# One shared PSUM bank for projections and turns, three banks for column scores, and value products joined in pairs

## Chip, core and metric

The kernel runs on one core of one Trainium2 chip. The metric is the device time of an execution in microseconds. Before the change three runs gave 1703.53 (the median), 1699.69 and 1707.5.

## What is computed

Four layers are added to x (16 batches, 512 tokens, 128 channels, float32), each on the layer norm of x: causal softmax attention, a mixture of experts, linear attention with positive features, and the same mixture of experts again. The change touches only the softmax attention, 16 heads of 8 channels:

```
qkv = einsum('btc,oc->bto', layernorm(x), W) + b
q, k, v = split(qkv, 3), each reshaped to (B, 16 heads, T, 8)
att = einsum('bhtd,bhsd->bhts', q, k) / sqrt(8)
att = softmax(where(causal, att, -inf), axis=-1)
y = einsum('bhts,bhsd->bhtd', att, v)
x = x + y
```

## The kernel before

`emit_softmax_attention` works on units: a unit is half a batch's heads (8 of 16), so there are 32. A unit takes four steps, a step handles two heads, and so 128 steps `s` from 0 to 127 carry the column scores. Each engine runs its own program over the same `s`, from -19 on (`run`); `falls(i, s, every, offset, count)` says whether a piece of work falls on this step. The order within an engine is thus written out by hand, and semaphores tie the engines together.

**Scores are computed twice.** In rows (`rows_tile`, seven steps ahead, `AHEAD`): queries on partitions, for the maximum of each row. In columns (`cols_tile`): keys on partitions, so that the exponentials can go straight into the product with the values; the negated row maxima enter as three more rows of the queries. q and k are split into three bfloat16 parts each, stacked to 72 rows (75 with the maxima's) in `q_stack` and `k_stack` by 18 copies a unit on SyncE's queue (L383, L354).

**Tiles.** A step has five tiles (`n` = 0 to 4) of 512 columns of row scores and five of column scores: 512; 384 and 128; 512; 384 and 128; 256 and 256. TensorE issues row tile n (L667), then column tile n (L691). VectorE reduces row tiles to maxima (L564, `reduce_tile`), with a scratch output `summed_rows`. ScalarE takes the exponentials (L485) into `probs`; GpSimd zeroes the triangle above the diagonal (L437, L440) when all five tiles of a step are there. Row tile n lies in bank `ps_max[n % 3]`, column tile n in `ps_exp[(p + n) % 2]`. As n starts anew in every step, row tiles 0 and 1 take the bank of the tile two before them in time:

```python
pe.wait_ge(rows_reduced, upto(i, 2 * PP * 16, 2 * (PP * p + (-1, 0, -2, 1, 2)[n])))
...
VALUES_AT = {(0, 2): 0, (0, 4): 3, (1, 2): 1, (1, 4): 2}
```

**Value products** (`times_values`, L729) are float32 and serve two steps at a time, four heads side by side in 32-column tiles of the array, into `ps_pv`. They go in four groups of 8 matmuls, one for each key tile j, over 512, 384, 256 and 128 columns; `VALUES_AT` names (s modulo 2, n) of each. After four steps ScalarE copies `ps_pv` (`y_cols`, L516), TensorE turns it (L770, into `ps_turn`), VectorE normalises (`normalise`, L546 and L549) and GpSimd adds to x (L456).

**Other work, by the step modulo 8 or 4.** The maxima of a unit are cut in three parts by VectorE (`cut_maxima`), turned by TensorE (L783, into `ps_turn`), copied by ScalarE (`max_rows`, L532) and put into `q_stack` by a copy on ScalarE's queue (L490). For each batch VectorE takes statistics (L619, L626) and scales x (L636); TensorE turns the result (L760), then computes q and k (L794) and, later, v (L751), all in `ps_build`; ScalarE and GpSimd split q and k into parts (L506, L509, L521, L427, L447); VectorE adds the bias of v (L652). The PSUM's eight banks are: three `ps_max`, two `ps_exp`, `ps_pv`, `ps_build`, `ps_turn`.

Of the kernel before, what the change touches and what calls it, by code (L numbers as in the profile page):

```python
# [23 lines left out]
H, D = 16, 8  # L24
# [227 lines left out]
def emit_softmax_attention(nc, g, a, src):  # L252
# [15 lines left out]
    with ExitStack() as ctx:  # L268
# [14 lines left out]
        summed_rows = sb("summed_rows", [128, 3, T], BF16)  # L283
# [48 lines left out]
        def run(eng, step):  # L332

            for s in range(-19, NP + 4):
                step(0, s)
# [21 lines left out]
        with nc.Block() as block:  # L357
# [48 lines left out]
            def _(pool):  # L406
                def step(i, s):
                    b = falls(i, s, 8, -18, NB)
# [12 lines left out]
                    for n in range(2):  # L421
                        b = falls(i, s, 8, -14 + n, NB)
                        if b is not None:

                            pool.wait_ge(qk_full_done, upto(i, 8, 4 * b + 2 * n + 2))
                            pool.sem_inc(g.passed_pool, 1)
                            pool.tensor_tensor(qk_full[:, n, :], qk_full[:, n, :], parts[:, b % 2, n, 0, :], ALU.subtract)\  # L427
                                .then_inc(left1_done, 1)

# [11 lines left out]
                    for n in range(2):  # L441
                        b = falls(i, s, 8, -14 + n, NB)
                        if b is not None:

                            pool.wait_ge(mid_done, upto(i, 4, 2 * b + n + 1))
                            pool.sem_inc(g.passed_pool, 1)
                            pool.tensor_tensor(parts[:, b % 2, n, 2, :], qk_full[:, n, :], parts[:, b % 2, n, 1, :],  # L447
                                               ALU.subtract)\
                                .then_inc(low_done, 1)
# [8 lines left out]
                    if isinstance(i, int) and s == -13:  # L458
                        fill_late(pool, g)
# [4 lines left out]
            def _(act):  # L464
                act.wait_ge(g.qk_bias_in, 16 * 4)

                def step(i, s):
                    p = falls(i, s, 1, 0, NP)
                    for n in range(PP):
                        if p is not None:  # L470
# [7 lines left out]
                            bank = ps_exp[(p + n) % 2]  # L478
# [13 lines left out]
                        b = falls(i, s, 8, -15, NB)  # L492
                        if n == 1 and b is not None:
                            act.wait_ge(xn_turned, upto(i, 2, b + 1))

                            act.wait_ge(v_done, upto(i, 2, b - 1))
                            act.activation(xn_t[:, b % 2, :], ps_build[:, :], ACT.Copy).then_inc(xn_t_done, 1)
                        for m in range(2):
                            b = falls(i, s, 8, -14 + m, NB)
                            if n == 1 and b is not None:  # L500
                                act.wait_ge(qk_done, upto(i, 4, 2 * b + m + 1))

                                act.wait_ge(low_done, upto(i, 4, 2 * b))
                                for f in range(2):
                                    act.wait_ge(stacked[f], upto(i, 2 * 16 * STACK_DMAS, 16 * STACK_DMAS * (b - 1)))
                                act.activation(parts[:, b % 2, m, 0, :], ps_build[:, :], ACT.Identity,  # L506
                                               bias=g.qk_bias[:, m:m + 1]).then_inc(qk_full_done, 1)
                            if n == 2 and b is not None:
                                act.activation(qk_full[:, m, :], ps_build[:, :], ACT.Identity,  # L509
                                               bias=g.qk_bias[:, m:m + 1]).then_inc(qk_full_done, 1)  # L510
                    u = falls(i, s, 4, 5, NU)
# [5 lines left out]
                    for n in range(2):  # L517
# [4 lines left out]
                    if s == -13:  # L522
                        act.wait_ge(low_done, 2)
                        stack_keys(act, 0)
# [1103 lines left out]
```

## Time and profile before

| | before |
|---|---|
| median of three runs | 1703.53 us |
| the profiled execution | 1700.91 us, its span 1699.2 us |
| granted clock of TensorE, mean | 0.975 |
| TensorE busy | 1587.7 us, 93% |
| weight loads busy | 932.1 us, 55% |
| VectorE busy | 1213.8 us, 71% |
| ScalarE busy | 921.8 us, 54% |
| GpSimd busy | 360.9 us, 21% |

The profile is of one execution. Its span runs from the first instruction to the last; the execution's own time is 1.7 us longer. The ends of matmuls are modelled, so matmuls are best read from start to start. A clock of 1.00 is 2.4 GHz, 0.50 is 1.2 GHz.

### The profile page before, as it was taken

Reading aid. Unit: us, or ns where it says so; the run is one execution under the profiler, and the core shown is the slowest. Engines: PE = TensorE matmul, PEld = TensorE weight load, DVE = VectorE, ACT = ScalarE, POOL = GpSimd, SP = SyncE. Lnnn points to the kernel's source line nnn. Section 1 sums busy time; section 2 is a strip of 40 time slices with the busy share of each in tenths; the row PEclk is TensorE's granted clock in tenths of the full one; section 3 lists DMA queues with packets and bytes.
Section 4 is the critical chain, followed back from the end, with each engine's and each line's share of the span. In section 5 each row is a group of like instructions: output and inputs, shape, how many; then the busy total and the mean of one; then the engine's idle time right before and its main releaser. Section 6 shows DMA issues by size and latency. Waiting matters only on the chain. (4 is left out here: it accounts for less than half of the span.)

```text
span 1699.2 us, 40668 instructions
## 1 busy us (share of the span) xinstructions
PE 1587.7 (93%) x14759; PEld 932.1 (55%) x14759; DVE 1213.8 (71%) x4249; ACT 921.8 (54%) x1458; POOL 360.9 (21%) x532
## 2 busy tenths in 40 slices
PE   1799999999999997899999799999999996999999
PEld 0344444444444442566665477777777774666665
DVE  2788887888888882777777365666656655777775
ACT  1277776777777776343443355555555552434443
POOL 3144443444444433100001000000000001000000
PEclk9699998999999999899999799999999998999999
DMA  3646444444543430000000000000000000000000
GB/s 65 115 76 99 78 66 59 69 64 67 71 64 60 67 49 2 1 1 0 0 0 0 1 2 2 3 2 3 2 2 3 2 2 2 1 25 0 25 25 26
DMA packets 59972, 50.97 MB, mean 30 GB/s; under 512 B 8108, under 2 KB 58268, under 8 KB 59804
## 3 DMA queue, kind: packets, MB, share of 16 engines
q1 hardware_dynamic: 57332, 47.06, 17.4%
q10 hardware_dynamic: 2472, 1.67, 0.6%
q8 instruction: 105, 1.72, 0.4%
q14 instruction: 63, 0.52, 0.2%
HBM read 5.87 MB, written 4.19 MB: 6 GB/s over the span
## 5 line engine op out<-in xcount | busy, mean ns | idle before, releaser
L564 DVE CUSTOM_DVE_ANT_0 summed_rows<-ps_max,mask_neg 128x512 bf16<-128x512 f32 (+3 forms) x1024 | 449.7, 485 | 91.6 <-PE ps_max L667 89.0
L485 ACT ACTIVATE probs<-ps_exp 128x512 f32<-128x512 f32 x640 | 362.2, 597 | 149.2 <-PE ps_exp L691 140.1
L667 PE MATMUL ps_max<-k_stack,q_stack 72*128 72x512 bf16 (+3 forms) x1024 | 254.1, 313 | 34.9 <-DMA k_stack<-parts 24.3
L1311 DVE TENSOR_TENSOR l_attn<-l_ps_attn,causal 128x1024 f32<-128x1024 f32 x128 | 156.7, 1224 | 167.4 <-PE l_ps_attn L1409 167.3
L691 PE MATMUL ps_exp<-q_stack,k_stack 75*128 75x512 bf16 (+3 forms) x1024 | 248.9, 305 | 10.6 <-ACT probs L485 3.8
L944 ACT ACTIVATE f_silu<-f_ps_gate 128x512 f32<-128x512 f32 x160 | 95.7, 598 | 227.6 <-PE f_ps_gate L1091 227.3
L667 PEld LDWEIGHTS ps_max<-k_stack,q_stack 72*128 72x128 bf16 x1024 | 81.9, 99 | 225.3 <-DVE row_max L564 153.9
L1077 PEld LDWEIGHTS f_ps_out<-w_down,f_hidden 128*128 128x128 f32 x1280 | 165.0, 191 | 55.2 <-issue 38.4
L729 PE MATMUL ps_pv<-probs,v_aug 128*32 128x512 f32 (+3 forms) x2048 | 192.0, 448 | 1.6 <-POOL probs L440 1.5
L1077 PE MATMUL f_ps_out<-w_down,f_hidden 128*128 128x128 f32 x1280 | 171.2, 277 | 2.5 <-DVE x_all L1018 2.5
L1091 PE MATMUL f_ps_gate<-f_xn_t,w_gate 128*128 128x512 f32 x320 | 169.1, 611 | 0.0
L437 POOL TENSOR_SCALAR_AFFINE_SELECT probs<-probs 128x768 f32<-128x768 f32 x128 | 110.9, 866 | 263.1 <-ACT probs L485 263.0
L1094 PE MATMUL f_ps_up<-f_xn_t,w_up 128*128 128x512 f32 x320 | 165.5, 599 | 0.0
L1409 PEld LDWEIGHTS l_ps_attn<-l_query_feat,l_key_feat 64*128 64x128 f32 x2048 | 124.2, 187 | 50.2 <-DVE l_attn L1311 27.8
L1409 PE MATMUL l_ps_attn<-l_query_feat,l_key_feat 64*128 64x128 f32 x2048 | 148.7, 285 | 1.4 <-DVE l_attn L1311 1.4
L691 PEld LDWEIGHTS ps_exp<-q_stack,k_stack 75*128 75x128 bf16 x1024 | 89.8, 99 | 78.7 <-ACT probs L485 47.5
L1041 DVE TENSOR_TENSOR f_gated<-f_ps_up,f_silu 128x512 f32<-128x512 f32 x128 | 88.5, 691 | 61.1 <-ACT f_silu L944 33.2
L1050 DVE TENSOR_TENSOR f_hidden<-f_ps_coef,f_gated 128x512 f32<-128x512 f32 x128 | 88.2, 689 | 37.6 <-PE f_ps_coef L1113 27.4
L1094 PEld LDWEIGHTS f_ps_up<-f_xn_t,w_up 128*128 128x128 f32 x320 | 61.7, 193 | 78.2 <-issue 64.3
L1256 ACT ACTIVATE l_query_feat<-l_ps_feat 128x1024 f32<-128x1024 f32 x64 | 62.0, 1021 | 70.5 <-PE l_ps_feat L1434 70.5
L911 POOL TENSOR_SCALAR f_ln_var<-f_ln_mv 128x4 f32<-128x4 f32 x32 | 6.2, 194 | 400.9 <-DVE f_ln_mv L1575 400.9
L564 DVE DVE_READ_ACCUMULATOR2_ANT row_max<- 128x1 f32 x1024 | 84.1, 82 | 0.0
(150 smaller groups left out, 2191.7 us busy)
## 6 DMA issues: line engine op xcount, KB each, us to landing
q_stack<-parts SPq DMA_DIRECT2D x288, 64.0 KB
k_stack<-parts SPq DMA_DIRECT2D x279, 64.0 KB
out_x<-x_all SPq DMA_DIRECT2D x3, 1024.0 KB, 5.1
x_all<-in_L_attn_a_x SPq DMA_DIRECT2D x3, 256.0 KB, 11.8
q_stack<-max_rows ACTq DMA_DIRECT2D x32, 24.0 KB
k_stack<-parts ACTq DMA_DIRECT2D x9, 64.0 KB
out_x<-x_all SPq DMA_DIRECT2D x1, 512.0 KB, 3.2
out_x<-x_all SPq DMA_DIRECT2D x2, 256.0 KB, 3.0
```

The lines of the kernel that those rows point to most:

```text
L437: pool.affine_select(out=d012, in_=d012, pattern=[[0, 6], [1, 128]], **tri)\
L485: act.activation(dst, src, ACT.Exp, scale=SCALE).then_inc(exp_done, 1)
L564: return dve.tensor_tensor_reduce(summed_rows[:, n % 3, col:col + w], bank[:, col:col + w], g.mask_neg[:, T - w:T], 1.0, LOWEST, ALU.add, ...
L667: return pe.matmul(bank[:, col:col + 128 * (j + 1)], qs[0:ROWS, hl, 128 * j:128 * j + 128], ks[0:ROWS, hl, 0:128 * (j + 1)], start=True, s ...
L691: return pe.matmul(bank[:, col:col + T - 128 * j], ks[0:MROWS, hl, 128 * j:128 * j + 128], qs[0:MROWS, hl, 128 * j:T], start=True, stop=True)
L729: last = pe.matmul(ps_pv[32 * c:32 * c + 32, 128 * j:T], v_aug[b % 2][:, j, HL * f + 2 * c + r, :], probs[:, quad % 2, c, COLS[j]:COLS[j] ...
L944: act.activation(silu[:, (e + n) % 2, :], ps_gate[(e + n) % 2][:, :], ACT.Silu)\
L1077: last = pe.matmul(ps_out[:, 128 * j:128 * j + 128], hidden[:, n, 128 * j:128 * j + 128], g.w_down[:, n, :], start=(n == 0 and j == 0), st ...
L1091: pe.matmul(ps_gate[par][:, :], g.w_gate[:, n, :], xt, start=True, stop=True)\
L1094: pe.matmul(ps_up[par][:, :], g.w_up[:, n, :], xt, start=True, stop=True)\
L1311: dve.tensor_tensor(attn[:, u % 2, k].rearrange("p r j t -> p (r j) t"), ps_attn[:, :, :].rearrange("p r (j t) -> p (r j) t", j=TILES), g. ...
L1409: last = pe.matmul(ps_attn[:, r, 128 * j:128 * j + 128], key_feat[at, u % 2, k, 128 * j:128 * j + 128], query_feat[at, u % 2, k, 128 * j:1 ...
```

## The change

- `ps_build` and `ps_turn` become one bank, `ps_misc`. `ps_exp` gets three banks.
- Both kinds of tiles go through their three banks by `(PP * p + n) % 3`, so that each tile waits for the tile three before it: row tiles on `rows_reduced`, column tiles on `exp_done`.
- The value products go in two groups of 16 matmuls: key tiles 0 and 3 after tile 3 of even steps, 1 and 2 after tile 3 of odd steps.
- The work in the shared bank is spread over the steps: by s modulo 8, the turn of xn at step 0, the maxima at the end of 1, q at 2, a turn of y at 3, k at 4, maxima at the end of 5, v at 6, a turn of y at 7. Each waits for the reader of the one before it. The parts of q are made in steps 2 and 3, those of k in steps 4 and 5 (before, in the same step as q or k). The layer norm starts a step earlier and its scaling is spread over two steps.
- `summed_rows` becomes a view of 256 unused float32 columns of `probs`.

```diff
-        summed_rows = sb("summed_rows", [128, 3, T], BF16)
+        summed_rows = lambda n: probs[:, 0, n, 1280:1536].bitcast(BF16)
-        ps_exp = [ps(f"ps_exp{n}", [128, 512]) for n in range(2)]
+        ps_exp = [ps(f"ps_exp{n}", [128, 512]) for n in range(3)]
         ps_pv = ps("ps_pv", [128, 512])
-        ps_build = ps("ps_build", [128, 512])
-        ps_turn = ps("ps_turn", [128, 512])
-        turn_bf = ps_turn[:, :].bitcast(BF16)
+        ps_misc = ps("ps_misc", [128, 512])
+        misc_bf = ps_misc[:, :].bitcast(BF16)
...
# GpSimd: the subtractions of q and k, each at its own step
+                    b = falls(i, s, 8, -12, NB)
+                    if b is not None:
+                        subtract_high(b, 1)
+                    b = falls(i, s, 8, -11, NB)
+                    if b is not None:
+                        subtract_middle(b, 1)
...
+                    b = falls(i, s, 8, -14, NB)
+                    if b is not None:
+                        subtract_high(b, 0)
+                    b = falls(i, s, 8, -13, NB)
+                    if b is not None:
+                        subtract_middle(b, 0)
...
# ScalarE
-                            bank = ps_exp[(p + n) % 2]
+                            bank = ps_exp[(PP * p + n) % 3]
...
-                            b = falls(i, s, 8, -14 + m, NB)
-                            if n == 1 and b is not None:
+                            b = falls(i, s, 8, -14 + 2 * m, NB)
+                            if n == 3 - m and b is not None:
...
+                            b = falls(i, s, 8, -13 + 2 * m, NB)
+                            if n == 3 - m and b is not None:
+                                act.wait_ge(left1_done, 2 * b + m + 1)
+                                act.activation(parts[:, b % 2, m, 1, :], qk_full[:, m, :], ACT.Copy).then_inc(mid_done, 1)
...
# VectorE
-                    bank = ps_max[n % 3]
+                    bank = ps_max[(PP * p + n) % 3]
...
+                        for half in range(2):
+                            b = falls(i, s, 8, -18 + half, NB)
+                            if b is not None and n < 2:
+                                j = 2 * half + n
...
-                        b = falls(i, s, 8, -4, NB)
-                        if b is not None and n == 2:
+                        b = falls(i, s, 8, -2, NB)
+                        if b is not None and n == 3:
...
# TensorE
-                    pe.wait_ge(rows_reduced, upto(i, 2 * PP * 16, 2 * (PP * p + (-1, 0, -2, 1, 2)[n])))
+                    pe.wait_ge(rows_reduced, upto(i, 2 * PP * 16, 2 * (PP * p + n - 2)))
...
-                    pe.wait_ge(exp_done, upto(i, PP * 16, PP * p + n - 1))
-                    bank = ps_exp[(p + n) % 2]
+                    pe.wait_ge(exp_done, upto(i, PP * 16, PP * p + n - 2))
+                    bank = ps_exp[(PP * p + n) % 3]
...
-                VALUES_AT = {(0, 2): 0, (0, 4): 3, (1, 2): 1, (1, 4): 2}
+                VALUES_AT = {(0, 3): (0, 3), (1, 3): (1, 2)}
...
+                        b = falls(i, s, 8, -2, NB)
+                        if n == 2 and b is not None:
+                            pe.wait_ge(max_rows_done, 2 * b + 1)
...
+                        b = falls(i, s, 8, -16, NB)
+                        if n == 2 and b is not None:
+                            pe.wait_ge(xn_done, b + 1)
+                            pe.wait_ge(y_norm_done, upto(i, 4, 2 * b - 5))
...
+                        b = falls(i, s, 8, -14, NB)
+                        if n == 3 and b is not None:
+                            pe.wait_ge(xn_t_done, b + 1)
+                            pe.wait_ge(max_rows_done, upto(i, 4, 2 * b - 2))
+                            pe.matmul(ps_misc[:, :], g.weights_t[:, 0, :], xn_t[:, b % 2, :], start=True, stop=True)\
+                                .then_inc(qk_done, 1)
+                        b = falls(i, s, 8, -12, NB)
+                        if n == 2 and b is not None:
+                            pe.wait_ge(qk_full_done, 4 * b + 2)
+                            pe.wait_ge(y_norm_done, upto(i, 4, 2 * b - 4))
+                            pe.matmul(ps_misc[:, :], g.weights_t[:, 1, :], xn_t[:, b % 2, :], start=True, stop=True)\
+                                .then_inc(qk_done, 1)
...
-                        if quad is not None and (s % 2, n) in VALUES_AT:
-                            times_values(i, quad, VALUES_AT[s % 2, n])
+                        if quad is not None:
+                            for j in VALUES_AT.get((s % 2, n), ()):
+                                times_values(i, quad, j)
```

## Rows read from the trace of the kernel before

**Rows 1.** Busy time by window: from:to, length, busy (instructions) of PE, PEld, DVE, ACT, POOL; clock, DMA.
```profile
76.50:675.00 598.50, 576.86 (x4522) 248.56 (x4521) 497.19 (x2313) 441.42 (x801) 258.02 (x369) 0.98 0.43 65
```
**Rows 2.** The exponentials (L485) from 290 to 590 us.
```profile
L485 ACT ACTIVATE probs<-ps_exp x321: 577/597/629, 290.3 to 589.6; 128x512 f32<-128x512 f32 x161
```
**Rows 3.** Busy time by window, the quiet middle of the stage.
```profile
290.00:590.00 300.00, 291.29 (x2313) 127.11 (x2312) 264.51 (x1234) 225.30 (x410) 136.61 (x194) 1.00 0.46 66
```
**Rows 4.** Who waited for whom from 290 to 590: us in total, times, longest.
```profile
PEld ps_max L667 <- DVE row_max L564: 74.0, 134, 0.8
ACT probs L485 <- PE ps_exp L691: 64.1, 104, 1.5
...
DVE summed_rows L564 <- PE ps_max L667: 33.9, 56, 1.3
...
PEld ps_exp L691 <- DMA q_stack<-max_rows: 3.1, 5, 1.1
```
**Rows 5.** TensorE in order of time: start, duration, instruction, merged count.
```profile
309.11 1.07 PE L729 MATMUL ps_pv<-probs,v_aug 128*32 128x512 f32 x8
310.11 0.39 PE L667 MATMUL ps_max<-k_stack,q_stack 72*128 72x384 bf16 x2
...
320.55 0.38 PE L667 MATMUL ps_max<-k_stack,q_stack 72*128 72x256 bf16 x2
320.77 0.38 PE L691 MATMUL ps_exp<-q_stack,k_stack 75*128 75x256 bf16 x2
321.08 0.43 PE L729 MATMUL ps_pv<-probs,v_aug 128*32 128x128 f32 x8
321.44 1.13 PE L794 MATMUL ps_build<-xn_t,weights_t 128*128 128x512 f32 x2
322.40 0.38 PE L667 MATMUL ps_max<-k_stack,q_stack 72*128 72x512 bf16 x1
```
**Rows 6.** All in order of time, at the end of the stage.
```profile
671.74 2.36 PE L729 MATMUL ps_pv<-probs,v_aug 128*32 128x512 f32 x32 [1.51 <-POOL probs L440]
```
**Rows 7.** TensorE in order of time: turns and v.
```profile
316.15 0.39 PE L783 MATMUL ps_turn<-ident_bf,max_parts 128*24 128x128 bf16 x4
316.47 1.12 PE L794 MATMUL ps_build<-xn_t,weights_t 128*128 128x512 f32 x2
...
325.29 0.60 PE L770 MATMUL ps_turn<-ident,y_cols 128*128 128x128 f32 x4
325.73 0.38 PE L667 MATMUL ps_max<-k_stack,q_stack 72*128 72x256 bf16 x2
...
364.64 1.05 PE L751 MATMUL ps_build<-weights_t,xn_t 128*128 128x128 f32 x8
365.53 0.39 PE L667 MATMUL ps_max<-k_stack,q_stack 72*128 72x384 bf16 x2
```
**Rows 8.** VectorE in order of time.
```profile
308.36 0.34 DVE L546 RECIPROCAL y_recip<-ps_turn 128x32 f32<-128x32 f32 x1
...
309.08 0.68 DVE L564 CUSTOM_DVE_ANT_0 summed_rows<-ps_max,mask_neg 128x512 bf16<-128x512 f32 x1
...
309.69 0.55 DVE L564 CUSTOM_DVE_ANT_0 summed_rows<-ps_max,mask_neg 128x384 bf16<-128x384 f32 x1
...
310.38 0.69 DVE L564 CUSTOM_DVE_ANT_0 summed_rows<-ps_max,mask_neg 128x512 bf16<-128x512 f32 x1
```
**Rows 9.** Copies: issues, GB/s in 40 slices of 324 to 364, a wait.
```profile
326.50 6.45 SPq L383 DMA_DIRECT2D q_stack<-parts  x9
...
GB/s 0 0 0 28 103 81 56 95 103 75 82 82 80 75 77 82 82 79 42 7 0 62 84 106 67 68 67 67 67 69 67 70 69 74 82 81 81 45 7 0
...
257.14 0.72 ACTq L490 DMA_DIRECT2D q_stack<-max_rows  x1
...
266.31 0.39 PE L691 MATMUL ps_exp<-q_stack,k_stack 75*128 75x512 bf16 x1 [1.09 <-DMA q_stack<-max_rows]
```
**Rows 10.** Busy time by window, the stretch after that wait.
```profile
267.30:277.50 10.20, 10.11 (x47) 3.53 (x47) 5.34 (x27) 4.76 (x9) 1.63 (x3) 0.50 0.51 81
```

More of the change, by code:

```diff
@@ L332, in run @@
         def run(eng, step):
-            for s in range(-19, NP + 4):
+            for s in range(-20, NP + 4):
                 step(0, s)
@@ L420, in step @@
                             .then_inc(rstd_done, 1)
[L421 to L428, printed above, removed]
                     p = falls(i, s, 1, 0, NP)
@@ L516, in step @@
                         act.activation(y_cols[:, :], ps_pv[:, :], ACT.Copy).then_inc(y_cols_done, 1)
-                    for n in range(2):
-                        b = falls(i, s, 8, -14 + n, NB)
-                        if b is not None:
-                            act.wait_ge(left1_done, upto(i, 4, 2 * b + n + 1))
-                            act.activation(parts[:, b % 2, n, 1, :], qk_full[:, n, :], ACT.Copy).then_inc(mid_done, 1)
-                    if s == -13:
+                    if s == -11:
                         act.wait_ge(low_done, 2)
@@ L605, in step @@
                             cut_maxima(i, u, n)
-                        b = falls(i, s, 8, -19, NB)
+                        b = falls(i, s, 8, -20, NB)
                         if n == 0 and isinstance(i, int) and i == 0:
@@ L744, in step @@
                             cols_tile(i, now, n)
-                        b = falls(i, s, 8, -4, NB)
-                        if n == 0 and b is not None:
-                            k_read = upto(i, 8, 4 * b + 8)
-                            pe.wait_ge(qk_full_done, min(k_read, 4 * NB) if isinstance(i, int) else k_read)
+                        b = falls(i, s, 8, -2, NB)
+                        if n == 2 and b is not None:
+                            pe.wait_ge(max_rows_done, 2 * b + 1)
                             for j in range(TILES):
-                                last = pe.matmul(ps_build[:, 128 * j:128 * j + 128], xn_t[:, b % 2, 128 * j:128 * j + 128],
+                                last = pe.matmul(ps_misc[:, 128 * j:128 * j + 128], xn_t[:, b % 2, 128 * j:128 * j + 128],
@@ L779, in step @@
                         pe.wait_ge(max_step, upto(i, 16, 4 * u + 4))
[L781 removed]
+                        if u % 2:
+                            pe.wait_ge(xn_t_done, min(NB, (u + 5) // 2))
+                        else:
+                            pe.wait_ge(qk_full_done, min(4 * NB, 4 * (u // 2 + 2)))
+                        if u >= NU - 8:
+                            pe.wait_ge(y_norm_done, u - 2)
                         for j in range(TILES):
[L783 removed]
+                            last = pe.transpose(misc_bf[0:PARTS * HL, 128 * j:128 * j + 128],
                                                 max_parts[:, j].rearrange("p n h -> p (n h)"), g.ident_bf[:, :])
                         last.then_inc(max_turned, 1)
[L786 to L795 removed]
                 run(pe, step)
```

98 lines of the change are left out of this document (43 added, 55 removed).

## The prediction

> **What bounds the kernel now.** I began with the busy time by stage. The stage that the diff touches is the one in which column scores run: 598.5 us of the span, TensorE busy 577 of them at a mean clock of 0.98 [rows 1]. Nothing else is edited. In its quiet middle the exponentials show the pace: 321 of them start between 290.3 and 589.6 us, so 320 intervals, five to a step, make 4.68 us a step and 37.4 us for the eight steps in which everything repeats [rows 2]. There are 128 such steps, 16 periods.
>
> Who sets the 37.4? VectorE is busy 264.5 of 300 us, 33.0 of a period; ScalarE 225.3, 28.1 of a period [rows 3]. TensorE's 291.3 can't be read that way, since the ends of matmuls are modelled: I read it from start to start. A score tile takes 0.22 (from 320.55 to 320.77). A group of value products takes 1.00 for 512 columns and 0.36 for 128 [rows 5]; so 128 columns cost 0.64 / 3 = 0.213 and each group has 0.147 on top. The score tile ahead of a group takes 0.32 and not 0.22: another 0.09 on entry. The groups of 384 and 256 columns come to 0.79 and 0.57 by that line. q and k take 0.96 each, v 0.89, a turn of y or xn 0.44, a turn of the maxima 0.32 [rows 5, 7].
>
> TensorE's own work in a period is therefore 80 tiles x 0.222 = 17.8; four pairs of steps with value products, each 1.00 + 0.79 + 0.57 + 0.36 + 4 x 0.09 = 3.08, 12.3; and 0.96 x 2 + 0.89 + 3 x 0.44 + 2 x 0.32 = 4.8. Sum 34.8 of 37.4. TensorE is the engine nearest to the bound, VectorE (33.0) is close behind, and some 2.6 us a period is lost because the two wait for each other in turn: the waits name row scores held up by the reduction (74.0 us in 300, mostly only the weight load, hidden under the value products), VectorE held up by row scores (33.9), and ScalarE by column scores (64.1) [rows 4]. Only the part of these that stops TensorE costs time.
>
> **The joined products.** Two groups a pair of steps in place of four: two joins, each saving the fixed 0.147 and the entry 0.09, so 0.47 a pair, 0.24 a step, 1.9 a period. The end of the stage shows what a join does: there four groups run together as 32 matmuls in 2.36 us [rows 6], where apart they need 2.72 plus the entries. Bounds: 0 (the fixed part belongs to each set of weights) and 1.9; I take 1.9, because of that row. The Trainium skill (TensorEngine Tiling (Array Packing), Key Properties) says that changing the tiling mode drains TensorE; these products use 32-column tiles between full-width scores, and by that rule too a join saves a drain in and one out. It changes nothing of the sum.
>
> **The banks.** Row tile n may now start when tile n-3 is reduced, always; before, tiles 0 and 1 needed the tile two before. Column tiles get a third bank as well. What it buys is read against VectorE: a tile takes 0.61 with one piece of 512 columns and 0.69 with pieces of 384 and 128 [rows 8]; the tile with two pieces of 256 I set at 0.69 too, so 2 x 0.61 + 3 x 0.69 = 3.3 a step. Of VectorE's 33.0 a period this leaves 6.6 for side work: two normalisations at 0.72 [rows 8], and by estimate 0.5 for each of two sets of cuts, 1.2 for statistics, 2.0 for scalings, 0.8 for the value bias. After the change a step without side work is 10 x 0.222 + 5 x 0.213 + 0.147 + 0.09 = 3.5 on TensorE. Against this the whole group of 1.3 us now falls between row tiles 3 and 4, so VectorE must live on three buffered tiles (2.0 us) and starves 0.2 (row tile 4 starts at 1.74; its modelled duration is 0.38 [rows 5], so I let VectorE read it 0.43 later); then it is ahead again, and the step stays at 3.5 to 3.56. So in plain steps the banks cover what the longer group uncovers, no more.
>
> **The single bank.** Every projection and turn now waits for the previous reader of one bank. I walked the eight steps from row tile 3 to row tile 3, with the durations above. Steps by s modulo 8:
> - into 0: 3.5 + turn of y 0.44 + turn of xn 0.44 = 4.4; but the turn of xn must wait for the normalisation in VectorE, which follows tile 4: row tile 4 starts at 2.18, is read from 2.6, reduced by 3.4 with the scalings ahead of it, the normalisation takes 0.72 [rows 8] and its signal 0.1, so the turn starts at 4.2 to 4.3 instead of 4.0; two xn scalings that moved here add up to 0.3. 5.0.
> - into 1: 3.56.
> - into 2: the four cuts of the maxima end 2.5 after row tile 3, TensorE is there at 2.2: 3.5 + 0.32 + 0.37 = 4.2.
> - into 3: q, 4.5; the exponential that frees the bank is 0.25 late, since two copies of q ran ahead of it: 4.7.
> - into 4: turn of y and k, 4.9, and k waits for the normalisation as above: 5.15.
> - into 5: statistics on VectorE (four and the aggregation, about 1.2) set it: 4.1.
> - into 6: as into 2, plus v 0.89: 5.1.
> - into 7: two scalings and the value bias add on VectorE, which is ahead: 3.9.
> Sum 35.7. Without waits TensorE would need 8 x 3.5 + 4.8 = 32.8, so 2.9 is lost to waits where 2.6 was: 1.9 saved, 0.2 given back, 1.7 a period, 27 us over 16. This walk is the soft term: bounds 0 and 2.9 for the waits, that is 32.8 (no wait, and VectorE's 33.0 then rules) to 37.4 or more.
>
> **What is moved.** Each of q and k is built at its own time, k two steps after q. GpSimd now takes q's last subtraction behind the masks of its step, so SyncE's copies of q for the even unit start about 3 us after the column scores that release them (the last exponential, two masks and a subtraction; an estimate), where now they start at once: row tile 4 of such a step at 325.73, the copies at 326.50 [rows 7, 9]. Queued behind that wait are 18 copies, and, because all transfers drain in order, ScalarE's small copy of the maxima. A unit's copies move from about 327 to 343, the next from 345 to 362 [rows 9]: they fill about 16 to 17 of each 18.7 us. The copy of the maxima was issued at 257.14 and the column scores waited for it until 266.31, 1.09 us of idle TensorE; such waits total only 3.1 us in 300 [rows 4, 9]. After: copies start 6.0 after row tile 3 of step 3; ScalarE's copy is issued 8 us later, when SyncE (nine in 6.45 us [rows 9]) has issued about two thirds of them, and should land at 13 to 15; the scores need it at 15.1. So hidden, but only just. The key rows are needed 19 us after the start and land after 17 to 18: about 1.5 us of cover. If the cover is gone, each period pays what is missing. I take 0, bounds 0 and 2.
>
> Moving the ones scratch of the reduction into unused columns of the probabilities changes no instruction. The start of the stage hangs on the first units' copies, which are issued as before: 0. In the seven steps without column scores and the seven without row scores I expect 1 to 3 us in either direction: 0.
>
> **Sum.** Profiled execution 1700.9 (span 1699.2 and 1.7 around it) - 27 = 1674; the median shown is 2.6 above the profiled execution, so 1677 for a median. A change of under 0.5% (8.5 us) can't be told from none here.
>
> **Rivals.**
> - More gain. The banks take most waits away, and VectorE (33.0) or the copies (two units at 16 to 17, say 34) become the bound: 34.3 a period, 3.1 x 16 = 50, 1653. For it: three buffers everywhere; against: VectorE stands idle in the long group.
> - No change. The waits in the single bank and the 2.5 us between row tiles 3 and 4 in q's step cost 1.7 a period more than my walk has: 37.4, about 1703. For it: six of eight steps hold a wait for another engine. The same time comes if a join saves nothing.
> - Slower: the late copies. If the maxima land at the end of the unit's copies (17 after their start, needed at 15.1), column scores wait 1.9 in each period, 30 us. That alone gives 1706. Such a wait of 1.09 stands just ahead of the stretch from 267.3 to 277.5 in which the granted clock was 0.50, its lower level; VectorE was busy 5.34 of 10.2 us there, where at 0.88 it does that in 6.1, so 4.1 us are lost [rows 10]. If a third of the periods see that too, it is 22 more: 1677 + 30 + 22 = 1729. It decides from about 2.2 us of wait a period on (1.7 + 8.5 / 16).
> The Trainium skill (TensorE: Matmul & The Clock Gate, A second HAM failure mode: psum-queue depth-cycling) tells of a kernel whose cycling through banks idled TensorE often enough for its clock to swing, which speaks against more cycling. The clock of 1.00 from 290 to 590, with banks cycled as well [rows 3], does not agree with it so far.
>
> **Chances.** The forecast 0.55, with its own range of 1662 to 1693; more gain 0.17; no change 0.14; slower 0.14. Faster by over 0.5%: 0.72; within: 0.14; slower: 0.14. The range reaches to 1651, which takes in most of the gain case, and to 1704, which leaves out the slow case and a little of no change.
>
> **What would show it.** Eight steps in 35.7 us, so 40 exponentials in that time; value products in groups of 16 matmuls with 1.2 us from start to start; VectorE's wait for row scores gathered ahead of tile 4; the turn of xn and k each a few tenths late behind the normalisation; SyncE's copies starting some 3 us later in even units; waits for the copy of the maxima still under 10 us in all. Wrong would be: waits for that copy of over a microsecond in each period; new stretches of clock 0.50; value groups that still cost the sum of their parts; or a period near 37.4 with the waits moved to the single bank.

## The result, and the profile after

The change made the kernel faster by 0.6%: median 1693.59 us (1688.12 to 1696.03, 10 runs) beside 1701.08 (1698.43 to 1713.02, 10 runs) for the kernel before on the same chip; ratio 0.9941, interval 0.9922 to 0.9960. The forecast was 1677. The sign and the stated range (1651 to 1704) held; the forecast's own range of 1662 to 1693 was missed by 0.6. The gain is 7.5 us by the medians, 10 by the ratio, where 27 were forecast. The profiled execution took 1696.03 us, the slowest of the ten, its span 1694.3.

I read it in the order of the prediction: stage, pace, waits. Busy time by window (from:to, length, busy (instructions) of PE, PEld, DVE, ACT, POOL; clock, DMA share, GB/s), answering to [rows 1] and [rows 3]:

```profile
75.50:659.00 583.50, 546.41 (x4488) 263.25 (x4486) 503.12 (x2314) 425.28 (x800) 255.35 (x366) 0.98 0.43 67
290.00:590.00 300.00, 282.43 (x2353) 137.73 (x2352) 272.75 (x1253) 222.23 (x418) 138.60 (x197) 0.99 0.46 68
```

From the first column tile to the last the stage takes 583.1 us, where it took 592.8: 9.7 less. In the quiet middle a period of eight steps now takes 36.3 (column tile to column tile), where it took 37.4 on average. The groups of VectorE there, of after (busy us, mean ns of one | idle before it and for whom):

```profile
L574 DVE CUSTOM_DVE_ANT_0 probs<-ps_max,mask_neg 128x512 bf16<-128x512 f32 (+3 forms) x525 | 230.9, 483 | 26.7 <-PE ps_max L678 26.5
L602 DVE CAST max_parts<-max_left 128x32 bf16<-128x32 f32 x17 | 9.5, 557 | 0.0
L595 DVE TENSOR_SCALAR max_parts<-row_max 128x32 bf16<-128x32 f32 x17 | 7.5, 442 | 0.0
L605 DVE TENSOR_TENSOR max_parts<-max_left,max_parts 128x32 bf16<-128x32 f32 x17 | 3.7, 215 | 0.0
```

and of before:

```profile
L585 DVE TENSOR_SCALAR max_parts<-row_max 128x32 bf16<-128x32 f32 x16 | 3.9, 243 | 0.0
...
L592 DVE CAST max_parts<-max_left 128x32 bf16<-128x32 f32 x16 | 2.8, 172 | 0.0
```

Only a few small cuts have grown: the cast that makes the second part of the maxima takes 557 ns on average where it took 172, the first cut 442 where it took 243. The 557 is a mean of two kinds: of the two sets of cuts in a period, the cast takes 0.90 us in the one that falls in the step of GpSimd's last subtraction for k, and 0.17 in the other. The reductions, which read PSUM, have not (483 ns; 485 before). The waits from 290 to 590 (us in total, times, longest), answering to [rows 4]:

```profile
ACT probs L496 <- PE ps_exp L702: 68.5, 91, 1.6
...
PEld ps_max L678 <- DVE row_max L574: 33.0, 85, 0.7
DVE probs L574 <- PE ps_max L678: 26.5, 45, 1.7
PEld ps_misc L817 <- DVE max_parts L605: 16.2, 17, 2.0
...
PE ps_misc L817 <- DVE max_parts L605: 11.4, 15, 1.8
...
PE ps_misc L770 <- DVE y_norm L559: 1.3, 8, 0.2
...
PE ps_misc L784 <- DVE y_norm L559: 1.1, 7, 0.2
```

Row scores wait half as long for the reduction as before (33.0 for 74.0), as the banks should have it. In its place TensorE stands 11.4 us before the turn of the maxima (L817). TensorE in order of time, in the step that has this turn and v, shows what one such wait is:

```profile
326.08 0.38 PE L678 MATMUL ps_max<-k_stack,q_stack 72*128 72x512 bf16 x1
326.30 0.38 PE L702 MATMUL ps_exp<-q_stack,k_stack 75*128 75x512 bf16 x1
326.91 0.39 PE L678 MATMUL ps_max<-k_stack,q_stack 72*128 72x384 bf16 x2 [0.23 <-DVE row_max L574]
327.14 0.38 PE L702 MATMUL ps_exp<-q_stack,k_stack 75*128 75x384 bf16 x2
327.45 1.28 PE L740 MATMUL ps_pv<-probs,v_aug 128*32 128x384 f32 x16
328.67 0.39 PE L678 MATMUL ps_max<-k_stack,q_stack 72*128 72x256 bf16 x2
328.90 0.38 PE L702 MATMUL ps_exp<-q_stack,k_stack 75*128 75x256 bf16 x2
330.20 0.39 PE L817 MATMUL ps_misc<-ident_bf,max_parts 128*24 128x128 bf16 x4 [0.92 <-DVE max_parts L605]
```

VectorE at the same time:

```profile
326.77 0.37 DVE L595 TENSOR_SCALAR max_parts<-row_max 128x32 bf16<-128x32 f32 x1
327.06 0.55 DVE L574 CUSTOM_DVE_ANT_0 probs<-ps_max,mask_neg 128x384 bf16<-128x384 f32 x1
...
328.46 0.91 DVE L602 CAST max_parts<-max_left 128x32 bf16<-128x32 f32 x1
```

and GpSimd:

```profile
326.25 0.86 POOL L451 TENSOR_SCALAR_AFFINE_SELECT probs<-probs 128x768 f32<-128x768 f32 x1
327.07 0.41 POOL L454 TENSOR_SCALAR_AFFINE_SELECT probs<-probs 128x256 f32<-128x256 f32 x1
328.17 1.16 POOL L421 TENSOR_TENSOR parts<-qk_full,parts 128x512 bf16<-128x512 f32 x1 [0.69 <-ACT parts L525]
```

GpSimd's subtraction for k runs from 328.17 to 329.33; the cast starts in it at 328.46 and ends with it at 329.37. The first cut likewise ends at 327.14, with the mask (327.11). VectorE is held, and the last cut, the turn and the reductions behind it are late. The Trainium skill (SBUF — State Buffer, Who interferes with whom) has it that a cast or tensor_scalar of VectorE in a two-port mode, or any VectorE instruction with two SBUF inputs while GpSimd reads SBUF, blocks until the one that began first is through. These rows agree (cast 0.91 us in place of 0.17).

Once, late in the stage, the wait is longer. GpSimd's next mask (584.35 to 585.22) then comes upon the last cut of the same set as well, and that cut takes 0.75 us where before takes 0.185 on average:

```profile
583.01 0.89 DVE L602 CAST max_parts<-max_left 128x32 bf16<-128x32 f32 x1
...
584.50 0.75 DVE L605 TENSOR_TENSOR max_parts<-max_left,max_parts 128x32 bf16<-128x32 f32 x1
```

The turn waits 1.76 us (until 585.31), the granted clock is at its lower level for 3.4 us from 586.4 on, and this period takes 38.5.

A second loss occurs once. The period of steps 8 to 15 takes 42.4 us and not 36.3; here and in the expectations it is called the third, counted from steps -8 to -1. SyncE's queue, then the wait of TensorE:

```profile
127.67 0.76 SPq L114 DMA_DIRECT2D x_all<-in_L_attn_a_x  x1
```

```profile
133.17 0.38 PE L678 MATMUL ps_max<-k_stack,q_stack 72*128 72x512 bf16 x1
135.77 0.61 PE L702 MATMUL ps_exp<-q_stack,k_stack 75*128 75x512 bf16 x1 [2.22 <-DMA q_stack<-max_rows]
```

```profile
136.00:143.00 7.00, 7.00 (x31) 2.71 (x30) 2.85 (x13) 3.66 (x6) 2.13 (x3) 0.53 0.62 131
```

ScalarE issued the copy of the maxima at 125.42, among the unit's copies; a load of four batches of x (1 MB) went out behind them at 127.67. The copy's packets moved only from 133 on. The column scores waited 2.22 us, and the granted clock was at its lower level for most of the 7 us that followed. A wait of 0.86 us for k's copies stands in the same period, at 120.1. The kernel before issues the same load at 127.47 and does not wait: its scores for that copy are due later, at 135.2.

### The profile page after: what moved, and what is told of

Same layout as the page of the kernel before. It is cut to its first block and busy times, and to the rows that moved or that the text cites. A ratio compares the mean times of both kernels' runs of the same rounds, so it can differ in the third digit from the quotient of the medians.

```text
span 1694.3 us, 40708 instructions
## 1 busy us (share of the span) xinstructions
PE 1569.1 (93%) x14759; PEld 951.2 (56%) x14759; DVE 1220.4 (72%) x4249; ACT 906.8 (54%) x1458; POOL 360.1 (21%) x532
## 5 line engine op out<-in xcount | busy, mean ns | idle before, releaser
L574 DVE CUSTOM_DVE_ANT_0 probs<-ps_max,mask_neg 128x512 bf16<-128x512 f32 (+3 forms) x1024 | 449.1, 483 | 77.5 <-PE ps_max L678 77.0
L496 ACT ACTIVATE probs<-ps_exp 128x512 f32<-128x512 f32 x640 | 343.8, 601 | 153.3 <-PE ps_exp L702 151.1
L740 PE MATMUL ps_pv<-probs,v_aug 128*32 128x512 f32 (+3 forms) x2048 | 167.3, 445 | 2.6 <-POOL probs L454 2.6
L1074 DVE TENSOR_TENSOR f_hidden<-f_ps_coef,f_gated 128x512 f32<-128x512 f32 x128 | 88.3, 690 | 38.3 <-PE f_ps_coef L1137 28.0
L702 PEld LDWEIGHTS ps_exp<-q_stack,k_stack 75*128 75x128 bf16 x1024 | 89.7, 99 | 40.4 <-ACT probs L496 15.0
L740 PEld LDWEIGHTS ps_pv<-probs,v_aug 128*32 128x32 f32 x2048 | 54.2, 110 | 101.8 <-issue 98.3
```

The source lines that it names most:

```text
L496: act.activation(dst, src, ACT.Exp, scale=SCALE).then_inc(exp_done, 1)
L574: return dve.tensor_tensor_reduce(summed_rows((PP * p + n) % 3)[:, col:col + w], bank[:, col:col + w], g.mask_neg[:, T - w:T], 1.0, LOWEST ...
L702: return pe.matmul(bank[:, col:col + T - 128 * j], ks[0:MROWS, hl, 128 * j:128 * j + 128], qs[0:MROWS, hl, 128 * j:T], start=True, stop=True)
L740: last = pe.matmul(ps_pv[32 * c:32 * c + 32, 128 * j:T], v_aug[b % 2][:, j, HL * f + 2 * c + r, :], probs[:, quad % 2, c, COLS[j]:COLS[j] ...
```

## The experiments

Three causes were weighed for the missing gain: **the held cuts** (the walk was about right, and GpSimd's moved subtraction holding VectorE's cuts costs the rest), **the joins** (they save less than 1.9 a period, or nothing), and **the copies** (the late copies and the x load cost the rest). The expectations, written before each run, number their theories each in their own text. "Period" is the one of eight steps, measured from column tile to column tile as above. Where a text names one number, it is that of the even periods; several kernels have few of these, so kernels are compared by the mean of seven (exponentials 240 to 520). Each ratio is to the kernel before on the same chip; what is said of periods and waits is of one profiled execution each. The stage is from first to last column tile; the last column is from the first matmul of the first mixture of experts to the first score matmul of linear attention, where the code is the same in all.

| kernel | mean of seven periods | stage | first mixture of experts |
|---|---|---|---|
| before | 37.5 | 592.8 | 281.3 |
| after | 36.4 | 583.1 | 285.4 |
| joins alone, on before | 38.3 | 610.4 | 284.5 |
| after without joins | 38.6 | 600.4 | 284.5 |
| other form of the cuts | 36.6 | 581.7 | 281.2 |
| subtraction cut short | 35.9 | 577.8 | 284.6 |
| cast on ScalarE | 36.0 | 575.8 | 281.3 |
| x one batch at a time | 36.4 | 582.0 | 286.1 |
| cast on ScalarE, x one batch at a time | 35.9 | 572.2 | 281.4 |
| rotation alone, on before | 37.1 | 590.2 | 284.2 |
| rotation and joins, on before | 37.6 | 601.2 | 285.4 |
| cast on ScalarE, two column banks | 38.1 | 609.9 | 286.2 |
| cast on ScalarE, four groups | 36.0 | 575.4 | 285.5 |
| the same, x one batch at a time | 35.9 | 568.2 | 285.4 |

**Joins alone, on the kernel before.**

```diff
-                VALUES_AT = {(0, 2): 0, (0, 4): 3, (1, 2): 1, (1, 4): 2}
+                VALUES_AT = {(0, 3): (0, 3), (1, 3): (1, 2)}
...
```

> The kernel before with one edit: the value products in two groups a pair of steps, behind tile 3; banks as before. The period is that of eight steps in the quiet middle of the stage: 37.4 us before, 36.3 after the whole change. Theory 1 (a join saves the fixed part and the entry, 0.47 us a pair of steps, and the old waits stay): 35.5, about 30 us less in all. Theory 2 (the long group starves VectorE and ScalarE where they have only two buffered tiles): the saving is eaten, 37.0 or more.

Measured: 1724.63 (1721.44 to 1728.67, 4 runs), ratio 1.0133 (1.0098 to 1.0167), period 38.1, in the mean 38.3 where before has 37.5. Its waits from 300 to 590:

```profile
ACT probs L485 <- PE ps_exp L691: 74.4, 97, 2.7
PEld ps_max L667 <- DVE row_max L564: 47.6, 101, 1.0
DVE summed_rows L564 <- PE ps_max L667: 44.5, 63, 2.2
...
PEld ps_exp L691 <- ACT probs L485: 28.3, 84, 0.6
```

With two banks of column scores the joined group starves both readers: VectorE waits 44.5 us in 290 for row scores (before: 33.9 in 300 [rows 4]), and column scores now wait for ScalarE. A join by itself costs.

**After without the joins.**

```diff
-                VALUES_AT = {(0, 3): (0, 3), (1, 3): (1, 2)}
+                VALUES_AT = {(0, 2): (0,), (0, 4): (3,), (1, 2): (1,), (1, 4): (2,)}
```

> The changed kernel with one edit: the value products in four groups at their old places; shared bank, third column bank and rotation stay. Theory 1 (the joins carry the gain, the banks alone give nothing): period 38.2, slower than the kernel before by about 13 us. Theory 2 (the banks carry the gain and the long group costs what the joins save): period 36.3 or less.

Measured: 1708.61 (1704.64 to 1719.09, 10 runs), ratio 1.0043 (1.0019 to 1.0067), period 38.1, and 39.7 in places. By itself this would say that the joins are worth 15 us, as the first theory has it. The trace says otherwise:

```profile
PE ps_misc L817 <- DVE max_parts L605: 9.5, 7, 1.4
```

```profile
300.00:590.00 290.00, 278.82 (x2183) 126.83 (x2176) 251.58 (x1159) 206.65 (x383) 124.05 (x177) 0.95 0.46 65
```

The cast is held here too (612 ns on average), the turn waits up to 1.4 us in seven of the periods, and a stretch of 3.4 to 6.8 us at the lower clock follows: the step with that turn takes 8.20 us where after has 5.82, and the mean clock is 0.95. What the missing joins cost can't be read from a kernel in which the held cut costs more; this needed a kernel without the hold (below).

**Another form for the two cuts.** Both with two SBUF inputs, with the same values:

```diff
-                        dve.tensor_scalar(cut(0), top, -1.0, None, ALU.mult).then_inc(max_step, 1)
+                        dve.scalar_tensor_tensor(out=cut(0), in0=top, scalar=-2.0, in1=top,
+                                                 op0=ALU.mult, op1=ALU.add).then_inc(max_step, 1)
...
-                        dve.tensor_copy(cut(1), max_left[:, :, :]).then_inc(max_step, 1)
+                        dve.scalar_tensor_tensor(out=cut(1), in0=max_left[:, :, :], scalar=0.0, in1=max_left[:, :, :],
+                                                 op0=ALU.mult, op1=ALU.add).then_inc(max_step, 1)
```

> The changed kernel with one edit: the first and the second cut of the maxima are written as VectorE instructions with two tensor inputs (-2t + t, and 0t + t), same results. Theory 1 (in the changed kernel GpSimd's subtraction, which moved, holds VectorE's cut, 0.91 us where it takes 0.17, so that the turn of the maxima at the end of step 5 is late; the other form is not held, as the third cut's row of 0.18 suggests): cuts at 0.17 to 0.2, the wait of TensorE for them 0.1 to 0.2 instead of 0.92, period 35.5 to 35.7. Theory 2 (VectorE is late at that place anyway, from the statistics of the step before): wait about 0.8, period 36.2 to 36.3. Theory 3 (any small instruction is held while GpSimd works): cuts as long as now, no change.

Measured: 1693.18 (1686.86 to 1698.50, 10 runs), ratio 0.9939 (0.9919 to 0.9959), period 36.4, the same as after. The new form is held as well:

```profile
L603 DVE SCALAR_TENSOR_TENSOR max_parts<-max_left 128x32 bf16<-128x32 f32 x16 | 8.6, 538 | 0.0
```

So the hold is not the cast's alone, and the first theory's guess that this form escapes it was wrong. The run says nothing against the held cuts as the cause, since it did not remove the hold.

**GpSimd's subtraction for k cut short.** Leaves out k's low part except for 4 columns from the third batch on.

```diff
-                    pool.tensor_tensor(parts[:, b % 2, n, 2, :], qk_full[:, n, :], parts[:, b % 2, n, 1, :], ALU.subtract)\
+                    w = T if n == 0 or b < 2 else 4
+                    pool.tensor_tensor(parts[:, b % 2, n, 2, 0:w], qk_full[:, n, 0:w], parts[:, b % 2, n, 1, 0:w], ALU.subtract)\
```

> The changed kernel with one edit: for all batches but the first two GpSimd's second subtraction for k works on 4 columns and not on 512; the lowest part of k is then not computed for the rest. Theory 1 (this subtraction holds VectorE's cut): the second cut of the maxima takes 0.17 in place of 0.91, period 35.5 to 35.7. Theory 2 (VectorE is late anyway): period 36.2 to 36.3, cut short but the wait of TensorE stays. This run can't tell the hold from an earlier start of the copies of k, which it also brings.

Measured, one run: 1688.14, span 1686.4, period 35.5. The cast is back. TensorE stands 3.7 us before the turn of the maxima between 300 and 590, where after has 10.5; its weight load waits half as long:

```profile
L603 DVE CAST max_parts<-max_left 128x32 bf16<-128x32 f32 x16 | 2.7, 170 | 0.0
```

```profile
PEld ps_misc L818 <- DVE max_parts L606: 8.2, 16, 0.7
```

Nothing of VectorE's or TensorE's code was touched. The hold is shown, and with it 0.8 us in an even period, 0.5 in the mean, since some periods now wait for copies (2.02 us at 571.6 the longest between 300 and 590). SyncE's copies of k start a little earlier here, so part of the gain may be theirs.

**The cast moved to ScalarE**, behind exponential tile 3:

```diff
-                        dve.wait_ge(max_step, upto(i, 16, 4 * u + 2))
-                        dve.tensor_copy(cut(1), max_left[:, :, :]).then_inc(max_step, 1)
+                        pass
...
+                        u = falls(i, s, 4, -3, NU)
+                        if n == 3 and u is not None:
+                            act.wait_ge(max_step, 4 * u + 2)
+                            act.activation(max_parts[:, :, 1, :], max_left[:, :, :], ACT.Copy).then_inc(max_step, 1)
```

> The changed kernel with one edit: the second cut of the maxima (a copy of 128x32) is done by ScalarE behind exponential tile 3, so that no VectorE instruction of the chain meets GpSimd's subtraction for k; all is computed. Theory 1 (the hold of VectorE by GpSimd is the wait of 0.92 at the end of step 5, and nothing else is needed there): that wait falls to 0.2 to 0.4, period 35.6 to 35.9 as in the run with the small subtraction (35.5), some 7 to 10 us less than the changed kernel. Theory 2 (that run gained by its earlier copies of k instead): period 36.2 or more.

Measured: 1685.09 (1682.35 to 1688.21, 6 runs), ratio 0.9911 (0.9887 to 0.9934), period 35.9, everything computed. The step with the turn of the maxima and v falls from 5.82 to 5.04 us; the others stay within 0.1 but for one, 4.57 where it was 4.16. TensorE stands 2.5 us before that turn between 300 and 590 (after: 10.5), its weight load 7.9:

```profile
PEld ps_misc L820 <- DVE max_parts L608: 7.9, 16, 0.7
```

**x loaded one batch at a time**, alone on after, and with the cast on ScalarE:

```diff
-                        if f == 1 and b < 3:
-                            load_x(sp, g, src, b + 1)
+                        if 1 <= u <= 12:
+                            sp.dma_start(g.x_all[:, u + 3:u + 4], src.x_v[:, u + 3:u + 4]).then_inc(g.x_rest[(u - 1) // 4], 16)
...
-dve.wait_ge(g.x_rest[b // 4 - 1], 16)
+dve.wait_ge(g.x_rest[b // 4 - 1], 64)
```

> The changed kernel with the loads of x one by one as in cast_singly, and nothing else. Theory 1 (the load of 1 MB ahead of the copy of the maxima makes the third period long): third period 36.3 to 37 in place of 42.4, the others as they are, 4 to 6 us less. Theory 2: third period still 40 or more.

> As act_cast, and the twelve later batches of x are loaded one by one behind the copies of units 1 to 12, in place of four at a time behind units 1, 3 and 5. Theory 1 (in the changed kernel the third period, 42.4 us for 36.3, is long because the copy of the maxima drains behind a load of 1 MB, and the clock falls after that wait): third period within 1 us of the others, 4 to 6 us less than act_cast, sum about 1680. Theory 2 (the long third period has another cause, such as the clock alone): it stays at 40 or more.

Measured: alone 1695.22 (one run), third period 38.9 where it was 42.4, the steady period unchanged at 36.3. With the cast: 1686.06 (1678.87 to 1691.11, 6 runs), ratio 0.9916 (0.9891 to 0.9941), third period 38.8 where it was 40.4. Both third periods lie above what the first theories allow and below what the second ones ask. The load is shown to cost 3.5 us of the third period's excess in after; of the rest the traces name a wait for k's copies (1.08 us at 120.0 in the first kernel, 1.49 at 120.2 in the second) and a stretch of 3.4 us at the lower clock behind it. In the whole time the gain doesn't show: 1686.06 beside 1685.09, each with a spread of 6 us or more. In the single run without the cast a late period of 40.0 (38.5 in after) took 1.5 of the 3.5 back.

**Row banks rotated on the kernel before**, with and without joins:

```diff
-                    bank = ps_max[n % 3]
+                    bank = ps_max[(PP * p + n) % 3]
...
-                    pe.wait_ge(rows_reduced, upto(i, 2 * PP * 16, 2 * (PP * p + (-1, 0, -2, 1, 2)[n])))
+                    pe.wait_ge(rows_reduced, upto(i, 2 * PP * 16, 2 * (PP * p + n - 2)))
```

> The kernel before with the rotation of the three row banks and nothing else. Theory 1 (the short distances at row tiles 0 and 1 are hidden under the value products and cost little): period 37.0 to 37.4. Theory 2 (they were a good part of the 2.6 us of waits): period 36.5 or less.

> The kernel before with the joins and the rotation of the three row banks (each row tile waits for the third before it); column scores keep two banks, projections and turns their own two. The joins alone gave a period of 38.1. Theory 1 (the rotation is what lets VectorE live through the long group): 36.0 or less. Theory 2 (the third column bank is needed too, since ScalarE starves with two): 37.0 or more.

Measured: rotation alone 1699.55 (one run), periods from 36.5 to 37.8; with joins 1713.38 (1710.14 to 1716.61, 5 runs), ratio 1.0077 (1.0051 to 1.0103), period 37.6. In the mean the rotation saves 0.4 a period, without one more bank; joins on top cost 0.5. In the whole time the rotation saves nothing that one run could show: before has a median of 1699.45 on that chip, and one period of the rotation's profile takes 43.2, with the lower clock from 263.4 on. Of the rotation with joins:

```profile
PEld ps_exp L691 <- ACT probs L485: 41.1, 130, 0.5
```

**Two banks of column scores in place of three**, with the cast on ScalarE and the joins:

```diff
-                    pe.wait_ge(exp_done, upto(i, PP * 16, PP * p + n - 2))
-                    bank = ps_exp[(PP * p + n) % 3]
+                    pe.wait_ge(exp_done, upto(i, PP * 16, PP * p + n - 1))
+                    bank = ps_exp[(PP * p + n) % 2]
```

> As act_cast, but column scores go through two banks again (wait for the tile two before). Theory 1 (the third column bank is what makes the long groups bearable, since joins and rotation with two gave 37.6): period 37.0 or more. Theory 2 (the separate banks for build and turn in that kernel were the difference, by another order of work): period below 36.3.

Measured, one run: 1723.82, period 37.9. With the joins the third bank is worth 2.0 in an even period, 2.1 in the mean:

```profile
PEld ps_exp L705 <- ACT probs L496: 49.1, 136, 0.9
...
PE ps_exp L705 <- ACT probs L496: 12.0, 31, 0.6
```

**Four groups, with the cast on ScalarE**; and with x one batch at a time too (the edits are those above, together):

> The changed kernel with the second cut on ScalarE (as act_cast) and the value products in four groups at their old places. In the run with four groups alone one step in eight took 8.2 us: 1.35 of wait for the held cut, then half clock; the other seven steps sum to 29.9. Theory 1 (the joins give nothing once three banks stand behind both kinds of scores; what they save at the switch is lost to the longer group): with the hold gone that step takes about 5.1, period 35.0 to 35.4, faster than act_cast with 35.9, about 1675. Theory 2 (the joins are worth their 1.9 a period): period 37.0 or more, slower than act_cast by 15 us or more.

> As four_cast, with the loads of x one by one. Theory 1: period as four_cast, third period no more than 2 us above the others, total 2 to 4 us below four_cast if the clock does not fall elsewhere. Theory 2 (at this pace the copies of the maxima arrive late in other periods too, and each such wait brings a stretch at half clock): as four_cast or slower, with waits for these copies of more than 10 us in all.

Measured: 1679.56 (1678.30 to 1685.91, 4 runs), ratio 0.9876 (0.9842 to 0.9909); and 1679.87 (1678.65 to 1694.57, 6 runs), ratio 0.9900 (0.9864 to 0.9936). Both periods are 35.9, that of the same kernel with joins. Of the first, from 300 to 590:

```profile
PEld ps_max L681 <- DVE row_max L578: 59.8, 103, 0.8
...
DVE probs L578 <- PE ps_max L681: 21.6, 64, 1.4
```

These two are the fastest kernels of the study, 1.0 to 1.2% below the kernel before and about 0.6 to 0.4% below the change by the ratios. So the joins saved nothing. The first theory's 35.0 to 35.4 was missed too: the step with the turn and v takes 5.94, not 5.1. The second kernel's third period was 36.6 where the first's was 43.3, and its column stage 568.3 us where the first's was 575.4; the profiled executions differ by 6.1 (spans 1678.1 and 1684.2). The medians don't differ, within spreads of 8 and 16 us.

## Why the prediction missed

The forecast had 1.7 us a period; the period fell by 1.1. The sum missed because the cuts of the maxima were sized too small in it, and what it gave to the joins came from the banks. The rest of the missing gain lies in single periods and outside the stage.

**The joined products: wrong.** The step was "two joins, each saving the fixed 0.147 and the entry 0.09 ... 1.9 a period". On TensorE alone it happened: groups of 16 matmuls are 1.22 us from start to start (327.45 to 328.67). But the period is 35.9 with two groups and 35.9 with four once the held cast is out of the way, and with two column banks joins cost 0.8 (on before) and 0.5 (on the rotation) in the mean. By the prediction's own sums TensorE has 34.8 of work with four groups and 32.8 with two; so of 35.9, waits are 1.1 with four and 3.1 with two. What TensorE saves in switching goes in waits: VectorE stands 25.8 us in 290 before row scores with two groups (cast on ScalarE) and 21.6 with four. With three banks the lower bound of that term, 0, was the right value; I had taken the other end because of a row from the stage's end [rows 6], where no score tile waits behind the group and no reader starves.

**The banks: wrong the other way.** I wrote that they "cover what the longer group uncovers, no more". With four groups, though, there is no long group to cover, and the banks and the spread work give 1.5 a period, together with the cast on ScalarE (37.5 to 36.0). 0.4 of it is what the rotation of the row banks gave on before; the rest, third column bank and shared bank together, was not split further. In the gain the two errors nearly cancel: 1.7 a period was forecast, and without the hold it is 1.5. That these two numbers are near each other is luck.

**The walk: its sum missed by 0.6 a period, about 10 us.** It came to 35.7; after has 36.3. The miss lies in one step. From row tile 4 to row tile 4 (turns of y and q counted to the step in which they then fall) the walk has 4.6, 3.6, 5.2, 4.2, 4.7, 4.1, 5.1 and 4.3 for steps 0 to 7; after takes 4.4, 3.6, 5.3, 4.4, 4.8, 3.9, 5.8 and 4.2. The mis-sized term is the cuts of the maxima, costed at 0.5 a set by an estimate and "2.5 after row tile 3". The set has four instructions, 243 + 182 + 172 + 185 ns already before, and in after 442 + 182 + 557 + 215 = 1.4 us. I treated GpSimd's moved subtractions as something that SyncE waits for, never as something that stands beside VectorE's cuts. "Into 6" (5.1, maxima and then v) is where it lands: the step with that turn and v takes 5.82 from row tile 4 to row tile 4, and 5.04 with the cast elsewhere. Removing the hold gave 0.4 (cast on ScalarE) and 0.5 (subtraction cut short; 0.8 in even periods) in the mean: 6 to 8 us over 16 periods. The late period of 38.5 belongs here too: three of the set's four cuts are held (0.66, 0.89 and 0.75 us), 2.2 us more.

**The waits in the single bank: right in kind, small.** The turn of xn and k wait for the normalisation 0.2 at a time, 1.3 and 1.1 us in all of 300. The wait for the cuts was there at the size of 11.4.

**The moved copies: right in the quiet middle, wrong once.** SyncE's copies for the even unit start 4.0 behind row tile 4 (323.99 and 319.99), where they started 0.8 behind: the 3 us of the prediction. "Hidden, but only just" held from 290 to 590: 0.6 us of weight-load wait and 0.2 of matmul wait. In the third period the x load was in the same queue, which I had not counted among what the copy is queued with; the copy came 2.2 us late, and the clock went down behind it: with the 0.86 for k's copies 6.1 us. That is the slow rival's mechanism, at one period in 16 and not in each. "All transfers drain in order" is not strictly so: the copy's packets moved from 133 on, behind the unit's copies issued before it, but packets of the x load, issued 2.2 us after it, moved from 129 on. The change also took such a period away: the one of 41.3 in before, with the wait of 1.09 [rows 9] and the lower clock behind it [rows 10], is 36.3 in after.

**Other stages: 0 was off by 4.1 in the profiled execution.** The first mixture of experts, whose code is unchanged, took 285.4 us where it took 281.3 in the profiled execution of before. Over all the profiled kernels this stage is either near 281.3 or from 284.2 to 286.2, and both lengths occur with the change in place (281.3 with the cast on ScalarE). So the 4.1 can't be put down to the change; its cause is not shown.

The account of the profiled executions: forecast -27, measured -4.9, so 22 are missing. The stage gained 9.7, so 17 are missing in it: 10 are the period (36.3 for 35.7, 16 times), 7 the periods that stand out. Those of after add 9.8 to an even pace (6.1 the third, 2.2 the late one); those of before added only 2.8, the one of 41.3 among them. Outside the stage the mixture of experts cost 4.1, and about 1 is left between the stages.

**The rivals.** More gain (34.3 a period) appeared in no kernel; the lowest was 35.5. The no-change rival named "a join saves nothing" as one of its conditions, and that condition is true; its time did not follow, since the banks gave what I had credited to the joins. The rule on cycling banks, cited from the Trainium skill (TensorE: Matmul & The Clock Gate, A second HAM failure mode: psum-queue depth-cycling): with three banks cycled in both kinds of tiles the mean clock from 290 to 590 is 0.99, so cycling alone did not bring the clock down in after. With two column banks and joins the rule fares better: joins alone has stretches of 3.4 us at the lower level, from 297.9 and from 451.5 on, with no TensorE wait of over 0.6 us anywhere near.

**Open.** Why the first mixture of experts has two lengths. How the 1.5 a period of banks and spread work divides beyond the rotation. Why k's copies come late once, near 120, and how much of the third period's rest that is (38.9, not 36.3, in after with the load split; 36.6 with four groups, where that wait is 0.63 and no lower clock follows).

## What to carry to other kernels

Before joining groups of matmuls to save switches, ask what the readers of the other banks live on meanwhile: the saving is real only if they have it buffered. When an edit moves a GpSimd instruction, lay its time beside VectorE's SBUF-only instructions as well as beside its own consumers, above all where a short one heads a chain. And an experiment that takes one part out is only read rightly after its trace shows that nothing else got worse with it: "after without joins" was slower by 15 us for another reason.

## What the runs showed of the hardware

- A cast of 128x32 on VectorE took 0.91 us beside a GpSimd subtraction of 1.16 us, 0.17 where that subtraction was cut short. A form with two SBUF inputs was held alike (538 ns on average), the first cut by masks (0.37). Reductions that read PSUM kept their 483 ns.
- The last cut (L605), with two SBUF inputs, took 0.75 us beside a mask (584.35 to 585.22). Not every recorded overlap holds: at 329.97 it took 0.18 while the record of a small GpSimd instruction, ln_rstd, ran from 329.89 to 330.92.
- Waits of TensorE and the lower clock level, in the column stage of all these traces: each of the waits for the copy of the maxima of 2 us or more (2.22 in after, 2.18, 2.88, 2.02, 2.15 and 3.73 in others) had a stretch of 3.4 to 6.8 us at the lower level beside or behind it. Waits of 1.35 us in each period (after without the joins) had one from the fourth period on, but not in the first three; one of 1.76 had it in after and not with the other form of the cuts; one of 0.93 had 13.7 us of it (rotation alone), while those of 0.92 in each period of after had none. The size of one wait does not decide it alone. It can cost more than the wait: in the third period of after, waits of 2.2 and 0.86 us became 6.1 lost.
